# Order of the token batches, x loads, query weights and constants in the first stage of a transformer block on eight cores

**Trace summary.** The page is one execution under the profiler, slowest core; times in us unless marked ns, Lnnn a source line. Parts: engine busy times, 40 slices in busy tenths (PEclk is TensorE's granted clock), DMA queues, the critical chain, the costliest instruction groups (busy, mean ns, idle before and its releaser), DMA issues.

```text
span 2837.9 us, 39983 instructions; the slowest of 8 cores (2823.2 to 2837.9 us)
## 1 busy us (share of the span) xinstructions
PE 2734.8 (96%) x14010; PEld 1213.2 (43%) x14010; DVE 1371.0 (48%) x1753; ACT 1460.4 (51%) x1550; POOL 105.8 (4%) x179
## 2 busy tenths in 40 slices
PE   2799999999999999999999999999999999999998
PEld 1344454455333333333333334544444444444443
DVE  3452255555588888887888886630000000000015
ACT  3364566666799999998999995330000000000011
POOL 1000000000000000000000000000000000011100
PEclk8899999999999999999999999999999999999999
DMA  9631133433000000034102003545334334349535
GB/s 207 149 134 43 62 121 132 134 119 108 21 15 13 17 16 13 13 57 72 31 13 61 17 9 56 163 109 100 62 73 75 65 69 75 60 87 138 75 51 193
DMA packets 100481, 214.69 MB, mean 76 GB/s; under 512 B 35560, under 2 KB 64744, under 8 KB 88752
## 3 DMA queue, kind: packets, MB, share of 16 engines
q0 software_dynamic: 50272, 91.91, 20.1%
q1 hardware_dynamic: 49440, 120.14, 13.4%
q10 hardware_dynamic: 576, 0.07, 0.0%
HBM read 281.65 MB, written 22.35 MB: 107 GB/s over the span
## 4 chain that ended last, share of the span: by engine, by line
PE 89%; DVE 3%; DMA 3%; ACT 3%; issue 2%; ACTq 0%; DVEq 0%; POOL 0%; SPq 0%; POOLq 0%
PE S_ps L1021 15%; PE yT_ps L978 14%; PE opb L1146 10%; PE gu L1117 10%; PE gu L1129 10%; PE kq_ps L924 10%; PE v_ps L897 7%; PE cps L1085 3%; PE dn_ps L996 2%; PE tp_ps L880 2%; DVE pacc_sb L566 1%; DMA xa<-x_my 1%; PE ssq_ps L931 1%; PE t_ps L1100 1%; PE gu L1133 1%
## 5 line engine op out<-in xcount | busy, mean ns | idle before, releaser
L794 ACT ACTIVATE P_sb<-S_ps 128x1536 bf16<-128x1536 f32 (+1 forms) x683 | 936.6, 1464 | 67.8 <-PE S_ps L1021 65.4
L566 DVE TENSOR_TENSOR pacc_sb<-P_sb,pacc_sb 128x1536 f32<-128x1536 bf16 x320 | 562.3, 1757 | 33.8 <-ACT P_sb L794 6.0
L1021 PE MATMUL S_ps<-qth,KV_sb 128*128 128x512 bf16 x2048 | 554.9, 379 | 2.9 <-DVE KV_sb L465 2.0
L978 PE MATMUL yT_ps<-P_sb,KV_sb 128*128 128x512 bf16 x2048 | 554.3, 380 | 0.1
L851 ACT ACTIVATE hid<-gu 128x512 bf16<-128x512 f32 x86 | 51.4, 597 | 574.8 <-PE gu L1134 574.7
L659 DVE TENSOR_TENSOR hid<-hid,gu 128x512 bf16<-128x512 bf16 x86 | 59.1, 687 | 579.2 <-ACT hid L851 579.2
L1117 PE MATMUL gu<-xn2T,wg_sb 128*128 128x512 bf16 x1376 | 312.5, 380 | 3.2 <-DMA wu_sb<-wu_r 3.2
L1129 PE MATMUL gu<-xn2T,wu_sb 128*128 128x512 bf16 x1376 | 311.0, 379 | 0.0
L978 PEld LDWEIGHTS yT_ps<-P_sb,KV_sb 128*128 128x128 bf16 x2048 | 200.1, 98 | 243.5 <-issue 2.7
L1146 PE MATMUL opb<-wdq_sb,hid 128*128 128x512 bf16 x1376 | 302.4, 379 | 0.0
L1021 PEld LDWEIGHTS S_ps<-qth,KV_sb 128*128 128x128 bf16 x2048 | 165.8, 97 | 308.2 <-issue 185.1
(11 more groups left out here) (117 smaller groups left out, 2002.9 us busy)
## 6 DMA issues: line engine op xcount, KB each, us to landing
xa<-x_my SPq DMA_DIRECT2D x72, 1024.0 KB, 5.2
wg_sb<-wg_r POOLq DMA_DIRECT2D x43, 512.0 KB, 5.2
wu_sb<-wu_r POOLq DMA_DIRECT2D x43, 512.0 KB, 7.1
wdq_sb<-wd POOLq DMA_DIRECT2D x40, 512.0 KB, 7.6
KV_sb<-wq_r POOLq DMA_DIRECT2D x16, 512.0 KB, 74.2
rdn_sb<-rdd SPq DMA_DIRECT2D x32, 256.0 KB, 3.7
wo_sb<-woT POOLq DMA_DIRECT2D x16, 512.0 KB, 5.3
out<-xa SPq DMA_DIRECT2D x8, 1024.0 KB, 7.3
```

Source lines behind the costliest of these rows:

```text
L566: v.tensor_tensor(pacc_sb[:, :], P[:, :], pacc_sb[:, :], ALU.add).then_inc(pacc_done, 1)
L794: a.activation(P_sb[X % 8][:, 0:n], S_ps[X % 2][:, 0:n], AF.Exp).then_inc(e_done, 1)
L978: mm = te.matmul(yT_ps[:, :], KVh[:, u // (2 * NKV), NT + kt * 128:NT + (kt + 1) * 128], P_sb[X % 8][:, (T % 3) * 512:(T % 3 + 1) * 512], ...
L1021: mm = te.matmul(S_ps[i % 2][:, (T % 3) * 512:(T % 3 + 1) * 512], KVh[:, h // NKV, kt * 128:(kt + 1) * 128], qth[h % 2][:, qb * 512:(qb + ...
```

**Timings so far.**

- median of 3: 2844.74 us (2842.27 to 3344.6)
- profiled execution: 2839.49 us, span 2837.9 us
- spans of the cores: 2823.2 to 2837.9 us
- granted TensorE clock, mean of a core: 0.989 to 0.993
- PE busy: 2734.8 us (96%)
- DVE, ACT busy: 48%, 51%
- chain that ended last: PE 89%, DVE 3%, DMA 3%, ACT 3%, issue 2%

**Reference program.**

```python
x = x + layernorm(attn(layernorm(x)))          # x: [1, 8192, 2048]
x = x + layernorm(ffn(layernorm(x)))
def attn(x):                                   # 16 heads, 4 KV heads, head size 128
    q, k, v = x @ Wq.T, x @ Wk.T, x @ Wv.T
    q, k = rms_norm(q), rms_norm(k)
    y = softmax(q @ k.T * 128 ** -0.5) @ v
    vn = v / maximum(norm(v), 1e-12)
    y = y - (y * vn).sum(-1) * vn
    return y @ Wo.T
```

**Patch.** The order of the tokens in `x_my` is rolled, so that the core's own tokens are tiles 8 to 15 (batches 2 and 3) instead of 0 to 7. In those batches K products stand between the V products and the transposes of the normalized V. The first four x tiles are asked for at once: tiles 2 and 3 land in free room of `KV_sb`; from tile 4 on there are two buffers as before. The 16 query weights share eight places and are asked for one at a time, the first eight as tiles are normalized, the others as query products end. `ones` and the small constants are set with memsets; only `eye` and `ebias` are loaded, each with its own semaphore, and each K weight has one as well.

```diff
+T0 = 8
+T1 = T0 + TPC // 128
-    wqb = lambda h: KVp[:, h, 6144:8192] if h < 4 else KVp[:, 4 + (h - 4) // 3, ...]
+    wqb = lambda h: KVp[:, 4 + h % 8 // 2, 3072 + 2048 * (h % 2):3072 + 2048 * (h % 2 + 1)]
+    xs = [at(KV0 + 16384 * (4 + i) + 6144, f"xs{i}", [128, D], F32) for i in range(2)]
+    xbuf = lambda t: xs[t - 2] if t in (2, 3) else xa[t % 2]
...
     def sync(s):
-            if t == 14:
-                s.wait_ge(ssq_free, FREED["vn", NMY - 1])
+            if t == 23:
+                s.wait_ge(ssq_free, FREED["vn", T1 - 1])
...
-            if t >= 2:
-                s.wait_ge(xn_done, t - 1)
-            s.dma_start(out=xa[t % 2][:, :], in_=x_my[t * 128:(t + 1) * 128, :]).then_inc(x_in[t % 2], 16)
+            if t >= 4:
+                s.wait_ge(xn_done, t - 1 if t >= 6 else t - 3)
+            if t == 4:
+                s.wait_ge(wk_in[0], 16)
+            s.dma_start(out=xbuf(t)[:, :], in_=x_my[t * 128:(t + 1) * 128, :]).then_inc(x_in[t % 4], 16)
...
     def gpsimd(g):
         for h in range(NH):
-            g.dma_start(out=wqb(h), in_=wq_r[h]).then_inc(wq_in[h // 4], 16)
+            if h < 8:
+                g.wait_ge(xn_done, 7 + h)
+            else:
+                g.wait_ge(kq_done, Q0 + 2 * (h - 8) + 2)
+            g.dma_start(out=wqb(h), in_=wq_r[h]).then_inc(wq_in[h % 8], 16)
...
     def vector(v):
-        v.wait_ge(consts_in, 64)
+        v.memset(consts_sb[:, :], 0.0).then_inc(dve_seq, dv.up())
+        v.wait_ge(dve_seq, dv.n)
+        v.memset(consts_sb[:, C_EPS_LN:C_EPS_LN + 1], 1e-5)
...
+        v.memset(ones_sb[:, :], 1.0).then_inc(consts_set, 1)
...
     def tensor(te):
-        te.wait_ge(consts_in, 64)
+        te.wait_ge(eye_in, 16)
         x_transposes(0)
         for b in range(NB):
             t = 4 * b
             i = JOB["k", b, 0]
+            if 2 <= b <= 3:
+
+                x_transposes(t + 2)
+                v_mm(t)
+                if b == 3:
+                    squares_sum(i - 1)
+                x_transposes(t + 3)
+                v_mm(t + 1)
+                if b == 3:
+                    vn_transposes(t - 1)
+                job(i)
+                vn_transposes(t)
+                v_mm(t + 2)
+                squares_sum(i)
+                job(i + 1)
+                vn_transposes(t + 1)
+                x_transposes(t + 4)
+                job(i + 2)
+                squares_sum(i + 1)
+                job(i + 3)
+                vn_transposes(t + 2)
+                x_transposes(t + 5)
+                v_mm(t + 3)
+                squares_sum(i + 2)
...
-        m["x_my"] = np.ascontiguousarray(np.concatenate([x[c * TPC:, :], x[:c * TPC, :]], axis=0))
+        m["x_my"] = np.ascontiguousarray(np.roll(x, T0 * 128 - c * TPC, axis=0))
```

More of the change, by code:

```diff
@@ L1 @@
+import math
 import numpy as np
@@ L125, in build @@
     KVp = KV_sb[:, :].rearrange("p (k w) -> p k w", k=2 * NKV)
[L126 to L129, removed]
+    xown = lambda cb: KVp[:, cb // 4, 3072 + (cb % 4) * TPC: 3072 + (cb % 4 + 1) * TPC]
+    wqb = lambda h: KVp[:, 4 + h % 8 // 2, 3072 + 2048 * (h % 2):3072 + 2048 * (h % 2 + 1)]
+    xs = [at(KV0 + 16384 * (4 + i) + 6144, f"xs{i}", [128, D], F32) for i in range(2)]
+    xbuf = lambda t: xs[t - 2] if t in (2, 3) else xa[t % 2]
+    vnh = lambda t: KVp[:, t - T0, 2048:2560]
+    vnT_own = KVp[:, :, 2560:3072]
     YT_sb = at(R0, "YT_sb", [128, NH * TPC], BF16)
@@ L205, in build @@
     ops = [opb[i] for i in (6, 7, 2, 3, 0, 1, 4, 5)]
[L208 to L211, removed]
+    eye_in, ebias_in, consts_set = sem("eye_in"), sem("ebias_in"), sem("consts_set")
+    x_in = [sem(f"x_in{i}") for i in range(4)]
+    wv_in, wk_in = [sem(f"wv_in{i}") for i in range(4)], [sem(f"wk_in{i}") for i in range(NKV)]
+    wq_in = [sem(f"wq_in{i}") for i in range(8)]
     a_var, a_neg, xn_done = sem("a_var"), sem("a_neg"), sem("xn_done")
@@ L258, in build @@
     for b in range(NB):
[L259 to L265, removed]
+        i = JOB["k", b, 0]
+        if b == 2:
+            USES += [("vn", 8), ("job", i), ("vn", 9), ("job", i + 1), ("vn", 10), ("job", i + 2)]
+        elif b == 3:
+            USES += [("job", JOB["k", 2, 3]), ("vn", 11), ("vn", 12), ("job", i), ("vn", 13), ("job", i + 1),
+                     ("vn", 14), ("job", i + 2), ("job", i + 3)]
+            USES += [("job", Q0 + k) for k in range(2 * NH - 1)]
+        else:
+            if b == 4:
+                USES += [("job", i - 1), ("vn", 15)]
+            USES += [("job", i + j) for j in range(NKV)]
     FREED = {k: i + 1 for i, k in enumerate(USES)}
@@ L337, in sync @@
                 for t in range(2):
-                    s.dma_start(out=xa2[t][:, :], in_=x_my[t * 128:(t + 1) * 128, :]).then_inc(xr_in[t], 16)
+                    s.dma_start(out=xa2[t][:, :], in_=x_my[(T0 + t) * 128:(T0 + t + 1) * 128, :]).then_inc(xr_in[t], 16)
             s.wait_ge(dnd_out, 16 * (u + 1))
@@ L354, in sync @@
                 s.wait_ge(xn2_done, 2 * (t + 1))
-                s.dma_start(out=xa2[b][:, :], in_=x_my[(t + 2) * 128:(t + 3) * 128, :]).then_inc(xr_in[b], 16)
+                s.dma_start(out=xa2[b][:, :], in_=x_my[(T0 + t + 2) * 128:(T0 + t + 3) * 128, :]).then_inc(xr_in[b], 16)
         s.wait_ge(x2_stored, 16 * NMY)
@@ L376, in gpsimd @@
         for j in range(NKV):
-            g.dma_start(out=wk_sb[:, j * D:(j + 1) * D], in_=wk_r[j]).then_inc(wk_in, 16)
+            g.dma_start(out=wk_sb[:, j * D:(j + 1) * D], in_=wk_r[j]).then_inc(wk_in[j], 16)
         for h in range(NH):
-            g.dma_start(out=wqb(h), in_=wq_r[h]).then_inc(wq_in[h // 4], 16)
+            if h < 8:
+                g.wait_ge(xn_done, 7 + h)
+            else:
+                g.wait_ge(kq_done, Q0 + 2 * (h - 8) + 2)
+            g.dma_start(out=wqb(h), in_=wq_r[h]).then_inc(wq_in[h % 8], 16)
         for cb in range(NCB):
@@ L428, in x_stats @@
             st = lnA[t % 4]
-            v.wait_ge(x_in[t % 2], 16 * (t // 2 + 1))
+            v.wait_ge(x_in[t % 4], 16 * (t // 4 + 1))
             for k in range(4):
-                v.bn_stats(bst1[:, 6 * k:6 * k + 6], xa[t % 2][:, k * 512:(k + 1) * 512]).then_inc(dve_seq, dv.up())
+                v.bn_stats(bst1[:, 6 * k:6 * k + 6], xbuf(t)[:, k * 512:(k + 1) * 512]).then_inc(dve_seq, dv.up())
             v.wait_ge(dve_seq, dv.n)
@@ L442, in xT_out @@
                 v.wait_ge(xtr_done, 2 * t + r + 1)
-                if t < NMY:
-                    v.tensor_copy(KVp[:, 2 * r:2 * r + 2, 2048:6144].rearrange("p k (c q) -> p k c q", c=4)[:, :, :, t * 128:(t + 1) * 128],
+                if T0 <= t < T1:
+                    v.tensor_copy(KVp[:, 2 * r:2 * r + 2, 3072:7168].rearrange("p k (c q) -> p k c q", c=4)[:, :, :, (t - T0) * 128:(t - T0 + 1) * 128],
                                   tp_ps[r][:, :].rearrange("p (k c q) -> p k c q", k=2, c=4)).then_inc(xnT_done, 1)
                     continue
-                if t >= NMY + 4:
+                if b == 1 or t >= T1 + 4:
                     v.wait_ge(v_done, t - 3)
@@ L456, in scale @@
             if kind == "k":
-                if b == 3:
+                if b == T1 // 4 + 1:
                     v.wait_ge(vn_stored, 16)
@@ L467, in vn_scale @@
         def vn_scale(t):
-            v.wait_ge(vsq_done, t + 1)
+            v.wait_ge(vsq_done, t - T0 + 1)
             v.tensor_reduce(rv4[t % 2][:, :], cat(qst[t % 2][:, :], NKV), AX.X, ALU.add).then_inc(vred_done, 1)
-            v.wait_ge(rv_done, t + 1)
+            v.wait_ge(rv_done, t - T0 + 1)
             r = rv4[t % 2][:, :].rearrange("p (h o) -> p h o", o=1).broadcast_to([128, NKV, 128])
@@ L474, in vnT_out @@
         def vnT_out(t):
-            v.wait_ge(vnt_done, t + 1)
-            dst = KVp[:, :, 1536:2048].rearrange("p (j b) q -> p j b q", b=2)[:, :, t // 4, (t % 4) * 128:(t % 4 + 1) * 128]
+            v.wait_ge(vnt_done, t - T0 + 1)
+            dst = vnT_own.rearrange("p (j b) q -> p j b q", b=2)[:, :, (t - T0) // 4, (t % 4) * 128:(t % 4 + 1) * 128]
             v.tensor_copy(dst, cat(vnT_ps, NKV)).then_inc(ssq_free, 1)
-        v.wait_ge(consts_in, 64)
+        v.memset(consts_sb[:, :], 0.0).then_inc(dve_seq, dv.up())
+        v.wait_ge(dve_seq, dv.n)
+        v.memset(consts_sb[:, C_EPS_LN:C_EPS_LN + 1], 1e-5)
+        v.memset(consts_sb[:, C_EPS_RMS:C_EPS_RMS + 1], RMS_EPS)
+        v.memset(consts_sb[:, C_QBIAS:C_QBIAS + 1], -0.5 * math.log(128.0))
+        v.memset(consts_sb[:, C_VNEPS:C_VNEPS + 1], 1e-24)
+        v.memset(ones_sb[:, :], 1.0).then_inc(consts_set, 1)
         x_stats(0)
@@ L482, in vector @@
         xT_out(0)
+        xT_out(1)
         x_stats(2)
@@ L486, in vector @@
             t = 4 * b
[L487 to L491, removed]
+            i = JOB["k", b, 0]
+            if b == 0:
+                xT_out(2)
+                xT_out(3)
+                x_stats(4)
+                scale(0)
+                x_stats(5)
+                scale(1)
+                x_stats(6)
+                xT_out(4)
+                scale(2)
```

(176 more changed lines are left out.)

4 lines of the change are left out of this document (1 added, 3 removed).

**Predicted.** TensorE was taken to bound the kernel (96% busy). First K product near 49 us, then steps of 32.7 plus about 4, about 33 and about 37, reach batch 3 at about 156 instead of 199; less 2, gain 41: 2803 us, range 2786 to 2824.

**Outcome.** New time over old: 0.988, so faster.

The kernel became 1.2% faster: the ratio to the kernel before is 0.988, 95% interval 0.9862 to 0.9898, some 34 us. Undisturbed executions took 2807.62 and 2808.95 us; the median of six, 2941.65 us, is no measure here, because four of them had the cores of one die at a lower clock. The forecast was 2803 us, range 2786 to 2824.

The account below looks back on a forecast made before the run.

Parts of the forecast that it names:

- a gain of 41 us: Start to batch 3: reached at about 156 us instead of 199, less 2 us for batch 3's own V copies.
- Two losses make up that start: Before batch 3: VectorE waits 16.4 us for constants, 23.9 for x tiles; TensorE waits 17.8 us for normalized V copies.
- the first loss: VectorE at the start: waits 16.4 us for constants, then 23.9 for x tiles behind 8 MB of query weights.
- The first K product comes near 49 us: Batch 0: 4 MB of x and 4 MB of weights need about 37 us; statistics, norm and transposes some 10.
- Batch 0 to 1 costs 32.7 plus about 4: Step between first K products of batches 0 and 1: 32.7 us for foreign tokens, about 4 for the lower clock.
- Batch 1 to 2 about 33, batch 2 to 3 about 37 with the V copies, whose waits mostly vanish: Next steps between first K products: about 33 us, then about 37 including V copies, their waits mostly gone.
- the 2 us taken back: Batch 3, own tokens: its own V copies take back 2 us of the lead at its first K product.
- Behind it the work is TensorE-bound and unchanged, so it should reach the end: After batch 3: TensorE-bound work is unchanged, so the 41 us gain should last to the end.
- Paced query weights ... close, but enough: Paced loads add 0.5 MB per 1 MB x tile: about 6.2 us of DMA against 8.2 us of TensorE work.
- the way to slower: Shared DMA delays x tiles, own batches and start cost as before, query products wait: about 2855 us; slower 0.02.

**Why the forecast held, and for which reason.**

The forecast was 2803 us from a gain of 41 us; the measured ratio of 0.988 makes some 34 us, and the range of 2786 to 2824 us holds the 2807.6 and 2809.0 us measured. The direction was right and the size near, in part by luck: the first K product came 4 us sooner than said and the step behind it took 8 us longer, and of the two losses named the second paid far more than the first. Times below are medians over the eight cores unless said otherwise. "The mark" is the first V product of batch 4, which comes behind the query products and has the same work ahead of it in all kernels; it was reached at 332.8 us before the change and at 300.3 after it.

- **Main cause.** The gain is the order of work in the two batches of own tokens. K products now stand between a V product and the transposes of its normalized copy, and VectorE and ScalarE take their work in another order too. With the own tokens moved to batches 2 and 3 but the old order of work kept there, all else as in the change, the mark was reached at 328.9 us: 28.6 of the 32.5 us hang on that order, and the time was 0.9983 of that of the kernel before, where the whole change has 0.988. This run changed the order on all three engines at once; which engine's part counts most was not taken apart. VectorE's and ScalarE's part shows in the traces of the first three own tiles (slowest cores): from the start of a V product to the scaling of its copy on VectorE took 9.7, 15.1 and 16.7 us with the old order and 7.9, 11.2 and 9.4 with the new, and other products fill what is left. The move alone was worth 3.9 us; whether the new order needs it is open, because no run has the new order with the own tokens first.
- **"Two losses make up that start": constants and x tiles behind query weights on one side, V copies on the other.** In the kernel before the two hang together, because VectorE does the statistics of the next x tile ahead of the V copy and so hands its wait for a tile on to TensorE. Two lines of its timeline show this at the first V copy; the fields in brackets are idle time and its releaser.

```profile
53.30 2.47 DVE L431 BATCH_NORM_STATS2 bst<-xa 128x6 f32<-128x512 f32 x4 [7.18 <-DMA xa<-x_my]
...
61.03 0.58 PE L905 MATMUL ssq_ps<-eye_sb,KV_sb 128*128 128x128 bf16 x4 [8.56 <-DVE KV_sb L472]
```

- **What the first loss was worth.** With memset constants, four x tiles at once and paced query weights, but own tokens first and in the old order, the ratio of times was 0.9994 (0.9973 to 1.0015), and pacing alone gave 0.9998. That is no clean test of feeding. As in the changed kernel, x tile 4 was not asked for until the first K weight had landed; VectorE waited 18.3 us for that tile ahead of the first V copy. The lead of 5.4 us at the first K product was still 4.9 at batch 2, before the query weights came beside the x tiles. Under the new order feeding did count, by one profiled execution of each kernel. With two x tiles at once the mark was reached at 303.9 us with loaded constants and 4 MB of query weights at the start, which is 28.9 of the 32.5 us, and at 296.0 with memsets and pacing, 7.9 us sooner. The change has only 3.6 us of this, because its four tiles at once, with that hold-back, cost 4.3.
- **"The first K product comes near 49 us."** Its own sum, about 37 for the transfers and some 10, makes 47; the product came at 45.4. But this number misled: it moves by 27 us just because foreign tokens, which need no V copies, run first. With tokens moved and the old order it was 44.6 us, and the total hardly changed. Moving a wait to a later batch is not removing it.
- **"Batch 0 to 1 costs 32.7 plus about 4."** This is the term of the sum that was mis-sized: it costs 45.0 us, 8 more than said. Three kernels without the hold-back of x tile 4 took 42.0, 42.0 and 42.6, two with it 45.0 and 46.1, so some 3 us are the hold-back. The rest shows in the slowest core of the changed kernel, whose step took 42.0 us: the next fence has TensorE's waits there for K squares (1.76 us) and for their scaling (2.92 and 3.04), and a V product in between that took 5.30 us instead of 3.62. Together they are 9.4 us, against the 9.3 by which 42.0 exceeds 32.7. The lower clock, for which 4 us were set, is 1.7 of them. ScalarE takes the squares and roots of K behind normalizations of 2.09 us each; no run changed that, so the cause of these waits is open. The last line falls into the next step, and there VectorE waited 5.28 us for an x tile ahead of the scaling.

```profile
54.83 0.38 PE L1009 MATMUL ssq_ps<-sq_sb,ones_sb 128*128 128x512 bf16 x1 [1.76 <-ACT sq_sb L786]
...
66.17 0.38 PE L1009 MATMUL ssq_ps<-sq_sb,ones_sb 128*128 128x512 bf16 x1 [2.92 <-DVE KV_sb L480]
66.40 5.30 PE L975 MATMUL v_ps<-wv_sb,xnT_sb 128*128 128x512 bf16 x16
74.74 0.38 PE L1009 MATMUL ssq_ps<-sq_sb,ones_sb 128*128 128x512 bf16 x1 [3.04 <-DVE KV_sb L480]
...
107.95 0.58 PE L1009 MATMUL ssq_ps<-sq_sb,ones_sb 128*128 128x512 bf16 x1 [4.64 <-DVE KV_sb L480]
```

- **"Batch 1 to 2 about 33, batch 2 to 3 about 37 with the V copies, whose waits mostly vanish."** Measured 31.6 and 36.5. The first leaves out a V product that now comes later (3.5 us), so it is about 35. TensorE's waits at the V copies fell from 31.4 us in the first 200 us to 1.1; the prediction had counted 17.8 of them.
- **The baseline and the 2 us taken back.** The sum started from the slowest core, which was at batch 3 at 199.2 us; the median core was there at 195.0. Some 4 us of the forecast gain were that core's own delay. Batch 3 was reached at 159.1 us where 156 were said, and from there to the mark the changed kernel takes 3.5 us more than the kernel before, which is the V product that comes later. These three differences take the 41 us to the 32.5 at the mark, to within rounding.
- **"Behind it the work is TensorE-bound and unchanged, so it should reach the end."** This held: 32.5 us at the mark, 31.8 at the first score product (726.6 against 694.8), some 34 by the ratio.
- **"Paced query weights ... close, but enough."** This held for the changed kernel: its step from batch 2 to 3 was 36.5 us, and 36.5 us as well with the first eight query weights asked for at the start. So the way to slower, x tiles delayed by that sharing, did not come about. With the own tokens first it did in part: there that step, with no V copies in it, grew from 32.7 to 35.2 us with pacing alone, and to 37.9 with four x tiles at once and memset constants besides.

The lower clock adds to the waits. Two lines of busy time by engine from 120 to 160 us, first the run with tokens moved and the old order, then the changed kernel, with PE first; behind the engines' busy times come the granted clock, DMA share and GB/s.

```profile
120.00:160.00 40.00, 28.89 (x154) 14.55 (x158) 18.48 (x35) 15.42 (x29) 1.06 (x2) 0.87 0.48 128
```

```profile
120.00:160.00 40.00, 37.43 (x238) 19.10 (x235) 26.24 (x50) 24.26 (x45) 1.44 (x3) 1.00 0.61 172
```

PE worked 28.9 us at a mean granted clock of 0.87, part of the time thus at the lower of its two levels (1.2 and 2.4 GHz), against 37.4 us at 1.00. After 5.52 us of idle time a K product took 6.08 us there, against 3.62 us in the changed kernel. The Trainium skill, page "TensorE: Matmul & The Clock Gate", section "Wait — 56ns, not 53.3ns?", gives 215.7 ns from one 512-column matmul to the next at the higher level; an estimate from it for the sixteen of a K product is 3.45 us. The trace agrees: in the changed kernel a K product begins at 124.06 us and what follows it at 127.51.

**What to carry to other kernels.**

- Where a small result goes from TensorE through two other engines and back, put independent matmuls between the product and its use, and arrange the programs of all the engines for it. Moving the chain to another batch without this left 0.9983 of the time, with it 0.988.
- A wait with a large total is not a gain until it is known what the engine does behind it. VectorE's wait for an x tile became TensorE's wait for a V copy here, because the one stood ahead of the other in VectorE's program. Compare at a mark behind which all kernels have the same work left (here the first V product of batch 4), not at the first product of a kind.

**What the runs showed that was not expected.**

- Asking for four x tiles at once, with the next one held back for the first K weight, gave nothing against two: ratios of 0.988 and 0.9883, and with two the first V product of batch 4 came 4.3 us sooner. The DMA engines were busy for all of the first 40 us either way (share 1.00 and 0.98), so a tile asked for earlier came at the cost of another transfer.
- Two x tiles of 1 MB on the SyncE queue, asked for at 14.5 and 20.3 us instead of both at some 36, nearly doubled TensorE's wait for V weights on the GpSimd queue, from 6.4 to 12.1 us (slowest cores), and put the first K product 5.1 us later. The Trainium skill, page "DMA: Bandwidth & Descriptors", section "Issuing engines are not separate DMA queues", says that transfers started by different engines run on the same 16 DMA engines and interleave; the trace agrees, in that tiles of one queue made the weights of the other late by these 5.7 us.
